# Mean and variance of x2 for three batches: from VectorE's bn_stats to ScalarE's accumulator and GpSimd

**Trace summary.** How to read it: one execution, slowest core, us unless ns; L and a number is a source line. 1 busy time by engine, 2 the same in 40 slices (tenths; PEclk the granted TensorE clock), 3 DMA queues, 4 the chain that set the end, 5 groups by cost and what they waited for, 6 DMA issues and landing times.

```text
span 375.8 us, 6284 instructions
## 1 busy us (share of the span) xinstructions
PE 316.4 (84%) x2216; PEld 258.3 (69%) x2216; DVE 299.8 (80%) x767; ACT 147.3 (39%) x269; POOL 141.8 (38%) x114
## 2 busy tenths in 40 slices
PE   5758378979998999798367979699959999999797
PEld 2216256758777877676255877588858889888695
DVE  2988998997999999999955977299939994899620
ACT  1899437445827764455423421104202042113100
POOL 6200698898789989994443000000000000000000
PEclk9995679989999999899959999899989999999999
DMA  7760052453585484341000010102020201002100
GB/s 212 244 174 2 2 185 84 147 200 114 194 255 144 124 288 172 113 112 28 0 2 1 2 42 9 36 1 70 3 44 2 47 23 42 0 9 62 44 2 28
DMA packets 21098, 30.62 MB, mean 81 GB/s; under 512 B 3097, under 2 KB 11377, under 8 KB 20817
## 3 DMA queue, kind: packets, MB, share of 16 engines
q1 hardware_dynamic: 17376, 25.11, 22.6%
q10 hardware_dynamic: 3456, 5.04, 4.0%
q0 software_dynamic: 240, 0.16, 0.3%
HBM read 25.97 MB, written 1.18 MB: 72 GB/s over the span
## 4 chain that ended last, share of the span: by engine, by line
PE 30%; DVE 14%; issue 2%; DMA 2%; SPq 2%; ACT 1%; POOL 1%; DVEq 0%; ACTq 0%; POOLq 0%
PE ps L1312 11%; PE ps L1292 7%; PE ps L1304 6%; PE ps L1279 3%; PE ps L1265 2%; DVE sb_arena L1026 2%; DMA sb_arena<-sb_arena 2%; SPq L331 2%; DVE sb_arena L928 1%; DVE sb_top L940 1%; DVE sb_topi L945 1%; DVE sb_arena L1034 1%; DVE sb_eq L988 1%; DVE sb_eq L983 1%; DVE sb_picked L992 1%
## 5 line engine op out<-in xcount | busy, mean ns | idle before, releaser
L393 POOL TENSOR_TENSOR sb_arena<-sb_du,sb_arena 128x1024 f32<-128x1024 f32 x31 | 73.7, 2391 | 2.9 <-DVE sb_du L785 1.5
L1312 PE MATMUL ps<-sb_e_up,sb_arena 128*128 128x256 f32 x256 | 57.1, 382 | 1.3 <-DVE sb_arena L928 1.3
L1292 PE MATMUL ps<-sb_arena,sb_e_down 128*128 128x256 f32 x256 | 56.0, 379 | 0.7 <-ACT sb_du L651 0.7
L575 ACT ACTIVATE ps<-sb_delta,sb_A 128x512 f32<-128x512 f32 x64 | 43.8, 689 | 26.8 <-DVE sb_arena L854 17.8
L1312 PEld LDWEIGHTS ps<-sb_e_up,sb_arena 128*128 128x128 f32 x256 | 48.1, 190 | 8.3 <-DVE sb_arena L928 1.5
L1292 PEld LDWEIGHTS ps<-sb_arena,sb_e_down 128*128 128x128 f32 x256 | 48.6, 190 | 7.4 <-ACT sb_du L651 0.9
L400 POOL TENSOR_TENSOR sb_arena<-sb_arena 128x1024 f32<-128x1024 f32 x16 | 37.7, 2357 | 13.0 <-DVE sb_arena L842 12.6
L928 DVE TENSOR_TENSOR sb_arena<-sb_arena,ps 128x2048 f32<-128x2048 f32 x8 | 18.3, 2286 | 29.7 <-PE ps L1304 29.7
L842 DVE TENSOR_TENSOR_SCAN ps<-ps,sb_arena 128x512 f32<-128x512 f32 x32 | 38.9, 1216 | 2.6 <-ACT ps L575 2.6
L657 ACT ACTIVATE sb_arena<-ps 128x512 f32<-128x512 f32 x32 | 19.1, 597 | 54.9 <-PE ps L1292 54.9
L842 DVE TENSOR_TENSOR_SCAN sb_arena<-ps,sb_arena 128x512 f32<-128x512 f32 x32 | 38.0, 1208 | 1.5 <-ACT ps L575 1.5
(11 more groups left out here) (144 smaller groups left out, 476.7 us busy)
## 6 DMA issues: line engine op xcount, KB each, us to landing
sb_arena<-bc_scratch SPq DMA_DIRECT2D x64, 256.0 KB, 3.6
sb_arena<-sb_arena SPq DMA_DIRECT2D x32, 96.0 KB, 2.2
sb_e_down<-e_downT ACTq DMA_DIRECT2D x1, 2048.0 KB, 9.0
sb_e_up<-e_up ACTq DMA_DIRECT2D x1, 2048.0 KB, 11.1
sb_x<-x SPq DMA_DIRECT2D x1, 1024.0 KB, 8.3
out<-sb_delta SPq DMA_DIRECT2D x8, 128.0 KB, 1.7
sb_gate_w<-gate_wT SPq DMA_DIRECT2D x1, 704.0 KB, 7.9
sb_up_w<-up_wT SPq DMA_DIRECT2D x1, 704.0 KB, 9.1
```

Source lines behind the costliest of these rows:

```text
L393: pool.tensor_tensor(dBu[:, slot], du[:, :, half * HT:half * HT + HT], bbc[:, slot, :].unsqueeze(1).to_broadcast([P, NC, HT]), ALU.mult).t ...
L575: act.activation(h_ps[:, g % BANKS, :], delta[:, c, half * HT:half * HT + HT], ACT.Exp, scale=A[:, c * DS + state:c * DS + state + 1]).the ...
L1292: last = pe.matmul(ps[:, 5 + n % 2, r * S:r * S + S], e_down[:, k, row * NK:row * NK + NK], xnT[:, k, :], start=(k == 0), stop=(k == DK_F ...
L1312: last = pe.matmul(out_ps[s], GT[:, r, s * P:s * P + P], e_up[:, r, :], start=(r == 0), stop=(r == ROWS - 1))
```

**Old kernel.**

| | before |
|---|---|
| time, median of 3 runs | 377.29 us (375.04 to 377.9) |
| profiled execution: its own time | 377.63 us |
| profiled execution: span | 375.8 us |
| mean granted TensorE clock | 0.94 |
| PE busy | 316.4 us (84%) |
| DVE (VectorE) busy | 299.8 us (80%) |
| ACT (ScalarE) busy | 147.3 us (39%) |
| POOL (GpSimd) busy | 141.8 us (38%) |

**Task.**

```python
def _layernorm(x, axis=-1, eps=1e-05):
    m = jnp.mean(x, axis=axis, keepdims=True)
    v = jnp.var(x, axis=axis, keepdims=True)
    return (x - m) / jnp.sqrt(v + eps)
...
x = x + jnp.tanh(g_xattn[0]) * _L0_xattn_ref(_layernorm(x, axis=-1), ctx_1024, ...)   # attention
x = x + jnp.tanh(g_ffn[0]) * _L0_ffn_ref(_layernorm(x, axis=-1), ...)                 # gated FFN, gives x2
x = x + jnp.tanh(g_xattn[1]) * _L1_xattn_ref(ctx_1024, _layernorm(x, axis=-1), ...)   # state-space scan of ctx, gated by silu(z), z the norm of x2
x = x + jnp.tanh(g_ffn[1]) * _L1_ffn_ref(_layernorm(x, axis=-1), ...)                 # experts picked by product keys
```

**Change tried.** For batches 0 to 2, VectorE's x2 ends with the addition. ScalarE takes the row sums of x2 (Copy with accumulator, 2 units behind X2_AT), GpSimd turns them into minus the mean, ScalarE takes the sums of squares about the mean (Square with that bias, 6 units behind X2_AT), GpSimd makes rstd and shift, and ScalarE writes the normed tile (10 units behind X2_AT; before, it was 6 units into the next batch). Batch 3 keeps bn_stats.

```diff
+Z_SUM, Z_SQUARE, Z_NORM = 2, 6, 10
...
+            def z_center(b):
+                pool.wait_ge(z_summed, (b + 1) * TB)
+                pool.tensor_scalar(minus_mean[:, b * TB:b * TB + TB], z_sum[:, :], -1.0 / D, None, ALU.mult).then_inc(z_mean, 1)
+            def z_power(b, n):
+                mine = slice(b * TB, b * TB + TB)
+                pool.wait_ge(z_squared, (b + 1) * TB)
+                pool.tensor_scalar(veps[:, mine], z_sq[:, :], 1.0 / D, EPS, ALU.mult, ALU.add).then_inc(veps_ready, 2)
+                pool.wait_ge(veps_ready, 2 * n)
+                pool.tensor_tensor(rstd[:, mine], veps[:, mine], minus_half[:, 0:TB], ALU.pow).then_inc(rstd_ready, 1)
+                pool.wait_ge(rstd_ready, n)
+                pool.wait_ge(z_mean, b + 1)
+                pool.tensor_tensor(shift[:, mine], minus_mean[:, mine], rstd[:, mine], ALU.mult).then_inc(shift_ready, 1)
...
                 for b in range(B):
+                    if b < B - 1 and g == at(b, X2_AT, Z_SUM) // NC + 1:
+                        z_center(b)
+                    if b < B - 1 and g == at(b, X2_AT, Z_SQUARE) // NC + 1:
+                        z_power(b, b * 2 + 5)
                     if b < B - 1 and g == at(b, X1_AT) // NC + 1:
-                        power((b + 1) * TB, TB, b * 2 + 4)
-                    if g == min(at(b, X2_AT) // NC + 1, 2 * DS - 1):
-                        power(b * TB, TB, b * 2 + (5 if b < B - 1 else 4))
+                        power((b + 1) * TB, TB, b * 2 + 4, b + 4)
+                    if b == B - 1 and g == 2 * DS - 1:
+                        power(b * TB, TB, b * 2 + 4, b + 4)
...
+            def z_sums(b):
+                act.wait_ge(x2_ready, b + 1)
+                act.sem_inc(act_passed, 1)
+                for t in range(TB):
+                    act.activation(zl[:, t, :], x[:, ds((b * TB + t) * D, D)], ACT.Copy, accum_out=z_sum[:, t:t + 1])\
+                        .then_inc(z_summed, 1)
+            def z_squares(b):
+                act.wait_ge(z_mean, b + 1)
+                act.wait_ge(z_summed, (b + 1) * TB)
+                for t in range(TB):
+                    act.activation(zl[:, t, :], x[:, ds((b * TB + t) * D, D)], ACT.Square,
+                                   bias=minus_mean[:, ds(b * TB + t, 1)], accum_out=z_sq[:, t:t + 1]).then_inc(z_squared, 1)
             def gate_x(b, n):
+                act.wait_ge(z_squared, min(b + 1, B - 1) * TB)
                 normed(zl, b * TB, n, zl_ready)
...
-                    if b and now == GATES[b][3] + 1:
-                        gate_x(b - 1, b * 2 + 3)
                     if b and now == TURNED[b]:
                         copy_zT(b - 1)
+                    if more and g == at(b, X2_AT, Z_SUM):
+                        z_sums(b)
+                    if more and g == at(b, X2_AT, Z_SQUARE):
+                        z_squares(b)
+                    if more and g == at(b, X2_AT, Z_NORM):
+                        gate_x(b, b * 2 + 5)
...
             def x2(b):
-                feed.begin(b)
                 dve.wait_ge(down_ps, b + 1)
                 dve.tensor_tensor(tile(b * TB, TB), tile(b * TB, TB), ps[:, 6, :], ALU.add).then_inc(x2_ready, 1)
-                dve.wait_ge(x2_ready, b + 1)
-                sums(feed, feed_step, b * TB, TB)
-                feed.end()
+                if b == B - 1:
+                    dve.wait_ge(x2_ready, b + 1)
+                    sums(feed, feed_step, b * TB, TB)
```

More of the change, by code:

```diff
@@ L86, in build @@
         minus_mean = sb("minus_mean", [P, NT])
+        z_sum, z_sq = sb("z_sum", [P, TB]), sb("z_sq", [P, TB])
         veps, rstd, shift = sb("veps", [P, NT]), sb("rstd", [P, NT]), sb("shift", [P, NT])
@@ L174, in build @@
         gains_ready = sem("gains_ready")
+        z_summed, z_mean, z_squared = sem("z_summed"), sem("z_mean"), sem("z_squared")
         in_ps, xpad_ready, conv_ready, u_ready = sem("in_ps"), sem("xpad_ready"), sem("conv_ready"), sem("u_ready")
@@ L363, in _, with power @@
             pool.wait_ge(iota_ready, 2)
-            def power(first, tiles, n):
-                pool.wait_ge(mv_ready, n)
+            def z_center(b):
[10 more added lines that the diff above has]
+                pool.tensor_tensor(shift[:, mine], minus_mean[:, mine], rstd[:, mine], ALU.mult).then_inc(shift_ready, 1)
+            def power(first, tiles, n, taken=None):
+                pool.wait_ge(mv_ready, n if taken is None else taken)
                 pool.sem_inc(pool_passed, 1)
@@ L418, in _ @@
                     times_b(g + STATES)
-            power(0, TB, 2 * B + 3)
-            power(TB, NT - TB, 2 * B + 4)
+            power(0, TB, 2 * B + 3, B + 4)
+            power(TB, NT - TB, 2 * B + 4, B + 5)
             all_added(pool, B)
@@ L680, in _ @@
             attn = Steps(TB)
-            feed = Steps(TB)
+            feed = Steps()
             keys = Steps()
```

**Predicted.** The prediction took VectorE to set the pace in the scan loop, with ScalarE waiting. It summed 377.3 - 2.4 (statistics off VectorE) + 0.4 (added ScalarE passes) = 375.3 us, range 372.8 to 378.0.

**Effect.** The kernel now needs 0.78% more time.

The changed kernel is slower: 379.74 us against 376.34 us, medians of 20 runs each, a ratio of 1.0078 (95% interval 1.0054 to 1.0101). The ratios here leave out executions more than 1.5% above the fastest of their kernel, so beside each one the mean of all runs is given: 379.8 us after, 376.8 us before.

A forecast was written before the change was run, and what follows sets the result against it.

The forecast's parts named there:

- VectorE paces the loop, and each batch's statistics cost it 1.2 us: Scan loop: VectorE runs with hardly a gap while ScalarE waits; dropping batch 1's statistics saves 1.2 us, batch 2 the same.
- Batch 0 gives nothing: Behind batch 0's statistics VectorE already waits 2.6 us for a ScalarE decay; that gap would only grow to 3.8 us.
- The relief shifts all that follows, 2.4 us: Statistics leaving VectorE for batches 1 and 2 save 2 x 1.2 = 2.4 us in the loop, shifting everything behind.
- Four passes of 0.6 us and four reads of 0.2 us per batch, in two pieces of 1.6 us: Work added on ScalarE: four passes and four accumulator reads, some 3.2 us per batch, split in two pieces.
- 0.4 us come back: ScalarE decays two or three 1.2 us scans ahead cover one added piece, barely beside a gate or norm; 0.4 us returns.
- GpSimd keeps its count of small operations: On GpSimd the number of small operations stays the same; no time was added for it.
- the sum: Whole kernel: 377.3 us before, minus 2.4 saved in the loop, plus 0.4 coming back, gives 375.3 us.
- The strongest way to slower: In-order ScalarE blocks decays behind passes and GpSimd's mean: 9.6 us exposed, about 383 us; slower by over 1% given 0.15.

**Why the prediction was wrong.**

Forecast were 375.3 us, in a range of 372.8 to 378.0; the median is 379.74 us. The main cause of the slower time is that the change put the norm of x2 of batch 0 on ScalarE ahead of copy_attT, the copy of batch 1's transposed attention weights, while the shift that this norm needs (minus the mean, times rstd) comes late from GpSimd. ScalarE works in order, so the copy stood 2.4 us behind its input, TensorE's attention product started late, and VectorE stood still for 3.1 us in front of x1 of batch 1 (the addition of the attention's output). About 1.6 us of these are TensorE's lower clock behind its stop. Three runs show the cause. The kernel before with nothing but the norm and GpSimd's rstd and shift moved to their new places took 380.2 us on the mean against 376.4 us, ratio 1.0119 (1.0062 to 1.0175). The changed kernel with that one norm behind the copy fell from 379.8 to 377.1 us, and with GpSimd's shift one iteration earlier to 376.5 us.

On ScalarE's order: the Trainium skill, "TensorE: Matmul & The Clock Gate", specification table, lists the queues of ScalarE, VectorE and GpSimd as strict first in, first out. The trace agrees: the copy's input was ready at 101.93 us, and it ran at 104.36, right behind the norm.

Point by point:

- *VectorE paces the loop, and each batch's statistics cost it 1.2 us.* Right: 1.30 and 1.29 us went behind x2 of batches 1 and 2.
- *Batch 0 gives nothing, because a wait that hangs on x2 through TensorE takes it up.* Right. With TensorE's first gate products at full clock, the scan behind that wait starts 6.80 us behind the start of the addition of x2, whether VectorE takes the statistics or not. At the lower clock it is 8.27 us with them (the trace before) and 8.35 us without (a second trace of the changed kernel).
- *The relief shifts all that follows, 2.4 us.* Nearly: with the statistics left out and nothing put in their place the loop, from x2 of batch 0 to x2 of batch 3, took 94.04 us against 96.25 us with them kept, 2.2 us less at the same clock behind x2 of batch 0. The whole kernel took 374.7 us on the mean against 376.5, 1.8 us less (0.8 to 3.3).
- *Four passes of 0.6 us and four reads of 0.2 us per batch, in two pieces of 1.6 us.* Too high: Copy took 0.41 us, Square 0.50 us, the reads 0.19 us, so that a piece took 0.9 or 1.1 us. The Trainium skill, "ScalarE: Activation LUTs", "What ACT_TABLE_LOAD costs", gives 186 ns + 0.833 ns per element for a pass with immediate scale and bias, and 280 ns with a pointer as bias; by that estimate 256 elements take 0.40 and 0.49 us. The trace agrees, with 0.41 and 0.50 us.
- *0.4 us come back, because a decay that runs ahead covers a piece.* As a price of the passes this held: with the passes added and VectorE's statistics kept, 377.3 us against 376.5, ratio 1.0017 (0.9984 to 1.005), and no new wait for decays; the interval holds 0.4 us as it holds zero.
- *GpSimd keeps its count of small operations.* The count held, but where they stand was what mattered, and here the sum failed. It priced the added work and left out the moved work. Batch 0's norm went from 95.99 to 103.36 us, and it now depended on a GpSimd step that began at 101.99 although the squares were done at 93.97: two products of 2.4 us each and a wait stood ahead of it. That term was missing from the sum. It measured 2.7 us (379.8 - 377.1, the norm behind the copy), 3.3 us (379.8 - 376.5, the earlier shift) and 3.8 us (the move alone).
- *The strongest way to slower: ScalarE blocks its decays, 383 us.* ScalarE's order was the right place to look, but it was the attention chain that was blocked, not the decays: VectorE's waits for decays stayed at 3.9 us in the loop, against 4.1 before, and with the statistics kept and the passes added they were 2.7 us.

With the three measured terms (relief, passes, moved norm) the sum is 376.5 - 1.8 + 0.8 + 2.7 to 3.8 = 378.2 to 379.3 us, against 379.7 measured. Each term is uncertain by 1 us or more, so that the last figure comes out this close is in part luck.

Still open is why the change gained nothing once the wait was gone. With the norm behind the copy the kernel took 377.1 us and with the earlier shift 376.5 us on the mean, against 376.4 before, although their loops were 2.1 us shorter than with the statistics kept (94.14 and 94.16 us against 96.25). In their traces the time from x2 of batch 3 to the end is longer instead, 199.7 and 198.7 us at a granted clock of 0.94. In the three traces of kernels that keep the statistics it is 196.1 to 197.0 us at 0.95 or 0.96. The kernel with the statistics left out is as long there in its one trace (198.9 us), but was 1.8 us faster over twelve runs. No run changed the clock behind the loop by itself.

**What to carry to other kernels.**

When work moves to an in-order engine, price the moved steps as well as the added ones: for each step in its new place, ask when its last input comes, and which step right behind it is on another engine's chain. A step without slack behind a step that waits inherits the wait. The cheap repair is to ask the producer earlier, in a gap that it has (GpSimd stood idle for 1.9 us some 5 us ahead of its late step), or to put the waiting step behind the urgent one; either took back about 3 us here (2.7 and 3.3 us), and what was left was level with the kernel before.

**What the runs showed of the hardware.**

A short stop of TensorE can cost twice. Before the change the attention product of batch 1 came directly behind TensorE's work before it, and its eight matmuls took 1.89 us. In both traces of the changed kernel TensorE first stood still for about 1.9 us, and the granted clock in the stretch of the product was 0.55 and 0.53, the lower level of 1.2 GHz for most of it; the same matmuls took 3.53 and 3.68 us. So of the 3.1 us wait about 1.6 us are the lower clock. Rows of the changed kernel's trace (us; busy time of PE, PEld, DVE, ACT, POOL; granted clock, DMA share, GB/s):

```profile
102.00:104.90 2.90, 0.66 (x4) 0.42 (x4) 2.87 (x5) 1.54 (x4) 2.74 (x4) 0.96 1.02 415
104.90:108.50 3.60, 3.53 (x9) 2.88 (x10) 0.58 (x1) 1.83 (x4) 3.53 (x3) 0.55 0.74 276
```

With the norm moved alone TensorE stood still for 2.19 us, but the clock fell only during the product, which took 2.42 us: where the clock falls differs from trace to trace. So it does for the first gate products behind x2 of batch 0: TensorE stood still for 1.30 to 1.59 us ahead of them in all eight traces, but ran them at the lower clock in two. Over all runs the mean granted clock was 0.941 before, 0.931 to 0.934 in the kernels with the wait at x1 of batch 1, and 0.938 in the two in which only that wait was taken away.

The sums by accumulator were dearer than bn_stats in engine time: 0.9 us of ScalarE for the sums of two tiles and 1.1 us for the squares, 2.0 us in all, against 1.3 us of VectorE for both statistics. The trace of the changed kernel has as many table loads on ScalarE as the one before, six.
